# Writing the zeros of three row buffers inside the first two steps of the state-space layer instead of before the expert stage

## What was changed

The three calls of `clear_rows` leave their place ahead of the weight packing. The first (4.19 MB) is issued at the end of the pipeline's first step of the state-space stage, the other two (7.34 MB) at the end of its second step. The old source, `zero`, is a tile whose memory is used again in the state-space stage, so a new tile `blank` of 128 x 128 zeros is written by GpSimd ahead of its other late constants, and SyncE waits for the count of constants.

```diff
-N_CONST = N_EARLY + 11
+N_CONST = N_EARLY + 12
...
+        blank = sb("blank", [P, D])
...
             def clear_rows(k):
                 n = units_of[k] * SEQ // P
                 sp.dma_start(xs_d[k][:, :].rearrange("(p a) d -> p a d", p=P),
-                             zero[:, 0:D].rearrange("p (a d) -> p a d", a=1).to_broadcast([P, n, D])).then_inc(packed, 16)
-
-            for b in range(len(BATCH)):
-                clear_rows(b)
+                             blank[:, :].rearrange("p (a d) -> p a d", a=1).to_broadcast([P, n, D])).then_inc(packed, 16)
+
...
                 if f:
                     spread_rows(f)
+                if not s and not m:
+                    sp.wait_ge(const_rdy, N_CONST)
+                    clear_rows(0)
+                elif not m:
+                    for b in range(1, len(BATCH)):
+                        clear_rows(b)
...
+            make(gp.memset(blank[:, :], 0.0))
             make(gp.memset(ones_e[:, :], 1.0))
```

## What the kernel has to compute

```python
x = _layernorm(x + _L0_attn_ref(x, W))            # linear attention
x = _layernorm(x + _L0_ffn_ref(x, ...))           # 32 experts, top 4
x = _layernorm(x + _L1_attn_ref(x, ...))          # state-space scan over 512 steps
x = _layernorm(x + _L1_ffn_ref(x, ...))           # 8 experts, top 2, plus shared
# _L1_ffn_ref
scores = softmax(xf @ gate_w.T); idx = top_k(scores + gate_b, 2)
y = sum over the two experts of score * expert(x);  return y + shared(x)
```

## The kernel as it stood

| what | value |
|---|---|
| median of three executions | 1779.49 us |
| lowest and highest | 1779.43 and 1781.33 us |
| the profiled execution, its own time | 1779.44 us |
| its span in the trace | 1777.8 us |
| mean granted TensorE clock | 0.882 |
| busy: PE, DVE, POOL, ACT | 80%, 77%, 78%, 54% |
| DMA, mean | 110 GB/s |

### Its profile

How to read it: one execution, slowest core, us unless ns; L and a number is a source line. 1 busy time by engine, 2 the same in 40 slices (tenths; PEclk the granted TensorE clock), 3 DMA queues, 4 the chain that set the end, 5 groups by cost and what they waited for, 6 DMA issues and landing times.

```text
span 1777.8 us, 23154 instructions
## 1 busy us (share of the span) xinstructions
PE 1416.3 (80%) x5849; PEld 846.1 (48%) x5890; DVE 1366.8 (77%) x2650; ACT 956.7 (54%) x1641; POOL 1384.8 (78%) x962
## 2 busy tenths in 40 slices
PE   5777744425998899889988998899888888999980
PEld 3666543322343344334433443344334467998860
DVE  3888831112999999999999999999999657558776
ACT  2555511104655665566556656664664455887750
POOL 2655565753999999999999999999998476777676
PEclk8999955557998999899998998999999898999995
DMA  5334268433223422242234223312430413555533
GB/s 154 117 93 120 86 197 181 63 43 132 76 74 121 138 90 66 118 137 76 74 124 137 63 86 125 137 60 88 163 126 7 146 51 110 158 156 154 153 96 102
DMA packets 195131, 195.44 MB, mean 110 GB/s; under 512 B 22520, under 2 KB 174008, under 8 KB 190776
## 3 DMA queue, kind: packets, MB, share of 16 engines
q1 hardware_dynamic: 172280, 168.95, 29.2%
q0 software_dynamic: 22784, 25.71, 7.1%
HBM read 137.26 MB, written 59.80 MB: 111 GB/s over the span
## 4 chain that ended last, share of the span: by engine, by line
PE 39%; DVE 22%; issue 12%; POOL 6%; DMA 3%; ACT 2%; DVEq 1%; POOLq 0%; another core or an unknown queue 0%; ACTq 0%; SPq 0%
PE bank L1324 15%; DVE hst L1733 12%; PE bank L1279 6%; DVE prod L1755 2%; POOL sorted_rows L874 2%; PE bank L1440 2%; PE bank L1441 2%; PE bank L1417 2%; PE bank L1430 2%; PE bank L1414 2%; PE bank L1313 2%; PE bank L1277 2%; PE bank L1337 1%; PE bank L1291 1%; DVE st L1493 1%
## 5 line engine op out<-in xcount | busy, mean ns | idle before, releaser
L819 POOL TENSOR_TENSOR dbx<-u,ball 128x1024 f32<-128x1024 f32 x256 | 613.5, 2493 | 6.0 <-POOL u L856 3.6
L1733 DVE TENSOR_TENSOR_SCAN hst<-bank,dbx 128x512 f32<-128x512 f32 x512 | 591.7, 1204 | 10.1 <-ACT bank L1035 5.2
L1324 PE MATMUL bank<-prod,ident 128*128 128x512 f32 x1024 | 522.5, 648 | 21.9 <-DVE prod L1755 16.7
L1035 ACT ACTIVATE bank<-dt,aneg 128x511 f32<-128x511 f32 x512 | 346.2, 687 | 274.7 <-DVE hst L1733 272.3
L1324 PEld LDWEIGHTS bank<-prod,ident 128*128 128x128 f32 x1024 | 210.5, 208 | 266.1 <-issue 215.4
L1755 DVE TENSOR_TENSOR prod<-hst,bank 128x1024 f32<-128x1024 f32 x192 | 233.3, 1215 | 17.2 <-DVE hst L1733 13.8
L828 POOL TENSOR_TENSOR prod<-hst,call 128x1024 f32<-128x1024 f32 x64 | 160.6, 2509 | 30.1 <-DVE hst L1733 30.0
L886 POOL DMA_INDIRECT yg<-expert_rows,row_of x128 | 125.6, 981 | 49.8 <-issue 37.2
L1308 PE MATMUL bank<-parts,sel_c 128*128 128x512 bf16 x152 | 61.4, 405 | 72.0 <-DVE prod L1755 71.4
L1279 PE MATMUL bank<-x2T,inc 128*128 128x512 f32 x256 | 116.2, 597 | 0.0
L874 POOL DMA_INDIRECT sorted_rows<-x3b,row_of x80 | 80.3, 1004 | 31.8 <-issue 24.4
(11 more groups left out here) (289 smaller groups left out, 2797.3 us busy)
## 6 DMA issues: line engine op xcount, KB each, us to landing
ball<-b_rows SPq DMA_DIRECT2D x32, 2048.0 KB, 7.2
call<-b_rows SPq DMA_DIRECT2D x16, 1024.0 KB, 9.5
xr<-sorted_rows SPq DMA_DIRECT2D x44, 256.0 KB
expert_rows<-yu SPq DMA_DIRECT2D x44, 256.0 KB, 2.5
sorted_rows<-zero SPq DMA_DIRECT2D x2, 4096.0 KB
xg_rows<-xg SPq DMA_DIRECT2D x16, 320.0 KB, 2.7
xt<-in_x SPq DMA_DIRECT2D x16, 256.0 KB, 3.0
xT<-in_xT SPq DMA_DIRECT2D x16, 256.0 KB, 3.3
```

Source lines behind the costliest of these rows:

```text
L819: gp.tensor_tensor(dbx[n % NDB][:, :, :], u[s.par][:, :, :], ball[:, n:n + 1, :].to_broadcast([P, NH, SEQ]), ALU.mult).then_inc(dbx_rdy, 1)
L1035: act.activation(da_ps[h][:, 1:SEQ], dt_[s.par][:, h, 1:SEQ], ACT.Exp, scale=aneg[:, h, n:n + 1]).then_inc(da_rdy, 1)
L1324: last = mm(y_ps[:, h, :], ident[:, :], from_[:, h, :], start=False, stop=(n == NS - 1), skip_group_check=True)
L1733: dve.tensor_tensor_scan(h_of[:, h, :], da_ps[h][:, :], dbx[n % NDB][:, h, :], 0.0, ALU.mult, ALU.add).then_inc(scan_rdy, 1)
```

## A guess before measuring

The prediction took the expert stage, where the change acts, to be bound by the chain of gathers, computing and scatters through GpSimd. It summed 3.7 + 1.5 - 0.7 = 4.5 us less, giving 1775.0 us, range 1770.0 to 1780.5 us.

## Timing with the edit

About level: a run takes 0.24% less time than it did.

| | before | changed |
|---|---|---|
| median | 1777.7 us (20 executions) | 1773.14 us (20 executions) |
| lowest and highest | 1771.57 and 1783.82 us | 1767.95 and 1777.09 us |
| ratio, 95% interval | | 0.9976 (0.9965 to 0.9986) |
| span of the profiled execution | 1777.8 us | 1770.7 us |

The kernel became faster by 0.24%; in microseconds that is 4.3, with an interval of 2.5 to 6.2 (the ratio times 1777.7). The kernel before was timed again beside the changed one, and its median is 1.8 us lower than the one in the first table.

The account below looks back on a forecast made before the run.

Parts of the forecast that it names:

- Its mechanism for the gain: Expert stage: zeros issued just before it share the transfer engines with the first gathers and scatters; the change removes this sharing.
- The first gather: Expert stage, first group's last gather on the chain: 6.34 us would become a late one's 2.60 us, 3.7 us less.
- The scatters: Expert stage, first scatter: 6.82 us against the last one's 3.20 us, partly hidden by gathers, so 1.5 us less counted.
- the later groups: Expert stage, groups after the first: they go at the pace of GpSimd's issues and gain nothing.
- The packing: Weight packing moves up into the zeros' old place and takes back some 0.7 us of the gain.
- The new memset on GpSimd: Added ahead of the expert stage: it falls before the lists are ready and costs nothing.
- The first block of zeros: State-space stage: 4.19 MB, 13 us at 328 GB/s, in a stretch with almost no traffic.
- The load of `rin` behind the second block of zeros: State-space stage: 7.34 MB end near 510 us, `rin` lands near 513 us, wanted at 522.01 us; some 9 us spare.
- The strongest way to a slower time: State-space stage: `rin` lands behind 522 us, GpSimd stands some 10 us, about 1785 us; chance of slower overall 0.13.

## Looking back

### Why the prediction was right, and where its steps were not

The main cause of the measured gain is that the zeros no longer share the transfer engines with the first gathers and scatters of the expert stage, and no longer push the packing of the weights on to the later ones. With 11.5 MB of zeros ahead of it the first group's last gather took 6.34 us, without them 2.59 us, and the stage from that gather to the first load of the next stage took 124.45 us against 118.80 us. Twice the zeros in the same place took it to 134.50 us. With the zeros moved but the packing of the weights held back to its old time it took 119.60 us. The kernel went from 1777.7 to 1773.14 us, ratio 0.9976 (0.9965 to 0.9986), which is 4.3 us less. The prediction said 4.5 us less. Its mechanism for the gain was right. That the total came so near is in part luck: some of its terms were wrong, and their errors went in opposite directions.

- The first gather was said to win 3.7 us. It won 6.34 - 2.59 = 3.75 us, and the first scatter was issued 14.50 us behind this gather's issue and not 18.26 us. The Trainium skill, "DMA: Bandwidth & Descriptors", section "Queues, rings and completion order", says that a DMA engine takes turns between the queues that have work, a packet at a time; the trace agrees in so far as the gather was stretched 2.4 times and not held until the zeros were through.
- The scatters were said to win 1.5 us beyond that, and the later groups nothing. The third scatter, which had waited 1.49 us for the first one into the same buffer and then waited 0.30 us, won 1.19 us. The third group won 0.86 us: its last gather had taken 4.70 us beside the packing, which the zeros had pushed back. That later groups gain nothing was wrong by this much.
- The packing, moved up into the zeros' place, was said to take 0.7 us back. This step failed in its sign. With the packing held back by some 30 us the stage became 0.80 us longer, not shorter: where the zeros stood, the large packing transfers are mostly over when the first gather starts (the transfer engines were 22% busy from 260 to 265 us), while the held ones met the first scatter, which took 6.53 us. They cost when something pushes them back. With 4.19 MB of zeros ahead of them their issue took 20.79 us instead of 7.30 us, and the first gather took 6.08 us again.
- The new memset on GpSimd was said to cost nothing, since the engine then waits for the lists anyway. This step failed, and it is the largest error. At its own place, at 247 us, it indeed costs nothing (from SyncE's first issue behind the attention loop to the first group's last gather it is 25.33 us in both kernels), but some 185 us later GpSimd stands for 2.86 us ahead of the product `u`. With the memset alone added to the kernel before, that wait appeared (2.59 us) and the kernel took 1781.83 us beside 1778.39 us, ratio 1.0017 (1.0003 to 1.0031); 0.9 us of that lie in the expert stage and are not explained. With the tile written by VectorE and all else as in the changed kernel the wait went, and the distance from `dt` to the first `dbx` fell from 7.62 to 5.30 us. So of the 5.65 us the change gives 2.09 us back, and not to the zeros.
- The first block of zeros was said to lie in a stretch with almost no traffic. It started beside 5 MB of spread loads (the rows that SyncE copies to all partitions), and the load of `rin` behind it landed only 27.1 us after its issue began, at 450.7 us. GpSimd asked for it at 461.47 us, so this cost nothing.
- The load of `rin` behind the second block of zeros was said to land with 9 us to spare. It did land in time, but with 1.5 us to spare (518.9 us against 520.38 us). The sizing took 328 GB/s from a slice in which zeros, gathers and packing ran together; the block itself moved at 348 GB/s at first and at about 290 GB/s later, and it started behind 2 MB and 1 MB of spread loads that were still moving. SyncE's issue of `rin` alone took 10.45 us behind it.
- The strongest way to a slower time was said to be this load, with GpSimd standing about 10 us. It did not happen in the changed kernel. With all 11.5 MB in that step it did: GpSimd stood 14.76 us in the traced execution, and the median was 1790.39 us, ratio 1.0069 (1.0045 to 1.0093). The mechanism was right, and the margin was a sixth of what was said.

The terms as they were measured make -5.65 + 2.09 = -3.6 us, within the interval of 2.5 to 6.2 us less. Each comes from one execution of each kernel, and the first is known to about 1 us: with the memset alone added and the zeros in their old place the stage took 125.35 us and not 124.45 us. The forecast of 4.5 us missed a cost of 2.1 us and was helped by undersizing the gain by 1.2 us; that both it and the measured 4.3 us are above 3.6 us is within the interval's width.

### What to carry to other kernels

A bulk transfer that nobody is waiting for can still have a price: it is paid by the short transfers on the chain that run beside it, here 3.7 us for the first gather of 2.6 us. Place it where no transfer is on the chain, and check what it pushes back on its own queue, both the work behind it and the load that a busy engine asks for next; 4.19 and 7.34 MB fitted in two steps, 11.5 MB in one did not. When an instruction is added to an engine, look also for waits "for nothing that the profile shows" further on in that engine's program, and try writing the same tile from another engine.

### What the runs showed of the hardware that was not expected

One added GpSimd instruction moved a wait of that engine that comes some 185 us behind it, and made it longer. In all five kernels that have the memset on GpSimd the wait stands ahead of `u` (2.59 to 2.86 us); in the three that have not, a wait of 0.32 to 0.75 us stands one instruction later, ahead of `dbx`. In the kernel before a packet of the instruction queue moves between 433 and 434 us, 3 to 4 us after the start of `dt` and 1.5 to 2.5 us ahead of `dbx`; in the changed kernel it moves between 429 and 430 us, 2.8 to 3.8 us after the start of `dt`, and 1.4 to 2.4 us ahead of `u`. In all eight kernels such a packet moves 3 to 4 us after the start of `dt`, with the memset or without it. This fits a block of GpSimd's program that is fetched at that point and begins one instruction earlier when the memset is in; then `u` waits for the block instead of running beside the fetch. That the instruction causes the wait is shown by adding and by removing it (the tile itself is there in both the kernel with VectorE's memset, which has no such wait, and the changed one); that the packet is that block is argued from its time only, as the trace doesn't name the engine that it was for.

The Trainium skill, "Runtime: NRT & Kernel Launch", section "Instruction fetch mechanics", says that instructions are fetched in blocks of 16 KiB, 256 instructions, and calls the cost of crossing a boundary mostly hidden. If the wait here is such a crossing, the trace does not agree: 2.86 us stood on the chain, and 2.09 us of them were lost.

The time that SyncE's issue of one load takes depended on what was ahead of it on the queue, and not by its bytes alone. The 256 KB load of `rin` was issued in 0.49 us by the kernel before, right behind 5 MB of spread loads. Behind the same loads and 4.19 MB of zeros it took 23.48 us. The spread loads moved in packets of some 16 KB and the zeros in packets of some 2 KB (28 packets for 0.46 MB, and 136 for 0.28 MB, in single microseconds of the changed kernel); whether the number of packets is the reason is not shown. The long issue did no harm there, because GpSimd asked for the load 14 us after it had ended (461.47 against 447.04 us).
